# Input rows in longer runs, held loads, and LayerNorm's scaling on another engine in an attention and FFN layer

## The edit

The host lays x out as the tile in on-chip memory has it: a partition of a pair of x is one run of 2 KB (two of 1 KB before), and one of the residual's rows a run of 4 KB (four of 1 KB before). Pair 2 is sent ahead of the qk_0 weights and the mask ahead of qk_1; W_O, the residual rows and the first FFN weights are issued only once the qk_0 weights have landed. The scaling of LayerNorm moves from VectorE to ACT, as scale times x plus shift; VectorE computes the shift (SH) and, instead of POOL, the variance plus epsilon. Five identity matmuls stand ahead of the first V step. The lists of ACT and VectorE change with it.

```diff
 PE_BEFORE = [
-    ("L", 0, 0), ("L", 1, 0), ("V", 0, 0), ("L", 2, 0), ("V", 0, 1), ("L", 3, 0), ("QK", 0, 0), ("QK", 0, 1), ("QK", 0, 2),
+    ("L", 0, 0), ("L", 1, 0), ("FILL", 0, 5), ("V", 0, 0), ("L", 2, 0), ("V", 0, 1), ("L", 3, 0), ("QK", 0, 0), ("QK", 0, 1), ("QK", 0, 2),
 ACT_BEFORE = [
-    ("W", 0, 0), ("L", 0, 0), ("W", 0, 1), ("L", 1, 0), ("V", 0, 0), ("L", 2, 0), ("L", 3, 0), ("V", 0, 1), ("QK", 0, 0),
+    ("NA", 0, 0), ("NA", 1, 0), ("L", 0, 0), ("W", 0, 0), ("NA", 2, 0), ("L", 1, 0), ("W", 0, 1), ("NA", 3, 0), ("V", 0, 0),
+    ("L", 2, 0), ("L", 3, 0), ("V", 0, 1), ("QK", 0, 0), ("QK", 0, 1), ("QK", 0, 2), ("S", 0, 0), ("S", 0, 1), ("V", 0, 2),
 ACT_AFTER = [
-    ("T", 15, 5), ("SIG", 0, 0), ("AE", 15, 1), ("L", 4, 0), ("AE", 14, 1), ("UP", 0, 0), ("UP", 0, 1), ("UP", 0, 2),
+    ("T", 15, 5), ("SIG", 0, 0), ("AE", 15, 1), ("NA", 4, 0), ("L", 4, 0), ("AE", 14, 1), ("NA", 5, 0), ("UP", 0, 0),
 DVE_BEFORE = [
-    ("N", 0, 0), ("N", 1, 0), ("NA", 0, 0), ("NA", 1, 0), ("N", 2, 0), ("L", 0, 0), ("N", 3, 0), ("NA", 2, 0), ("L", 1, 0),
-    ("NA", 3, 0), ("V", 0, 0), ("L", 2, 0), ("L", 3, 0), ("V", 0, 1), ("QK", 0, 0), ("QK", 0, 1), ("QK", 0, 2), ("S", 0, 0),
+    ("N", 0, 0), ("N", 1, 0), ("SH", 0, 0), ("SH", 1, 0), ("N", 2, 0), ("L", 0, 0), ("N", 3, 0), ("SH", 2, 0), ("L", 1, 0),
+    ("SH", 3, 0), ("V", 0, 0), ("L", 2, 0), ("L", 3, 0), ("V", 0, 1), ("QK", 0, 0), ("QK", 0, 1), ("QK", 0, 2), ("S", 0, 0),
 DVE_AFTER = [
-    ("T", 15, 3), ("T", 15, 4), ("O", 14, 0), ("N", 4, 0), ("T", 15, 5), ("NA", 4, 0), ("AE", 15, 1), ("L", 4, 0),
-    ("AE", 14, 1), ("O", 15, 1), ("O", 14, 1), ("N", 5, 0), ("UP", 0, 0), ("UP", 0, 1), ("UP", 0, 2), ("NA", 5, 0),
+    ("T", 15, 3), ("T", 15, 4), ("O", 14, 0), ("N", 4, 0), ("SH", 4, 0), ("T", 15, 5), ("AE", 15, 1), ("L", 4, 0),
+    ("AE", 14, 1), ("O", 15, 1), ("O", 14, 1), ("N", 5, 0), ("SH", 5, 0), ("UP", 0, 0), ("UP", 0, 1), ("UP", 0, 2),
...
             def load_x(n):
-                sp.dma_start(x_all[:, n * LB:(n + 1) * LB, :], xk_blocks[:, n * LB:(n + 1) * LB, :]).then_inc(x_in[n], 16)
+                sp.dma_start(arena[:, n * LB * D:(n + 1) * LB * D], xk[n]).then_inc(x_in[n], 16)
...
             load_x(0)
             load_x(1)
             load_w("v", 0)
+            load_x(2)
             load_w("qk_0", 0)
-            load_x(2)
             load_x(3)
+            sp.dma_start(hidden_keys[:, S - DIAG:], mask).then_inc(mask_in, 16)
             load_w("qk_1", 0)
-            sp.dma_start(hidden_keys[:, S - DIAG:], mask).then_inc(mask_in, 16)
+
+            sp.wait_ge(w_in["qk_0"], 16)
             load_w("o", 0)
-            sp.dma_start(stream[:, :, :], xq_blocks).then_inc(xq_in, 16)
+            sp.dma_start(flat(stream), xq).then_inc(xq_in, 16)
             load_ff(ABS_OF[0])
...
             def norm_scale(n):
 
                 at = slice(LB * n, LB * (n + 1))
-                hold(ln_mv, n + 1)
-                gp.tensor_scalar(var_eps[:, at], mean_var[:, at, 1], EPS_LN, None, ALU.add).then_inc(ln_eps, 1)
                 hold(ln_eps, n + 1)
                 gp.tensor_tensor(rstd[:, at], var_eps[:, at], minus_half[:, at], ALU.pow).then_inc(ln_rstd, 1)
...
+                elif kind == "NA":
+                    x, b0 = (x_all, LB * h) if h < XN else (stream, LB * (h - XN))
+                    act.wait_ge(ln_shift, h + 1)
+                    for b in range(LB):
+                        n = LB * h + b
+                        sc.activation(normed[:, ln_blocks(h)[b], :], x[:, b0 + b, :], ACT.Identity, bias=shift[:, n:n + 1],
+                                      scale=rstd[:, n:n + 1]).then_inc(ln_normed[h], 1)
...
                     last.then_inc(ln_mv, 1)
-                elif kind == "NA":
-                    x, b0 = (x_all, LB * h) if h < XN else (stream, LB * (h - XN))
-                    at = range(LB * h, LB * (h + 1))
+                    dve.wait_ge(ln_mv, h + 1)
+                    dve.sem_inc(dve_held, 1)
+                    two = slice(at[0], at[-1] + 1)
+                    ve.tensor_scalar(var_eps[:, two], mean_var[:, two, 1], EPS_LN, None, ALU.add).then_inc(ln_eps, 1)
+                elif kind == "SH":
+                    two = slice(LB * h, LB * (h + 1))
                     dve.wait_ge(ln_rstd, h + 1)
-                    for b in range(LB):
-                        ve.tensor_scalar(normed[:, ln_blocks(h)[b], :], x[:, b0 + b, :], mean_var[:, at[b], 0:1], rstd[:, at[b]:at[b] + 1],
-                                         ALU.subtract, ALU.mult).then_inc(ln_normed[h], 1)
+                    ve.scalar_tensor_tensor(out=shift[:, two], in0=mean_var[:, two, 0], scalar=-1.0, in1=rstd[:, two],
+                                            op0=ALU.mult, op1=ALU.mult).then_inc(ln_shift, 1)
...
+                elif kind == "FILL":
+                    for _ in range(i):
+                        te.matmul(pj_ring[-1][:, 0:P], ident[:, :], ident[:, :], start=True, stop=True)
```

More of the change, by code:

```diff
@@ L201, in build @@
     ALU, ACT, AX = mybir.AluOpType, mybir.ActivationFunctionType, mybir.AxisListType
-    xk_blocks = xk.rearrange("(n p) d -> p n d", p=P)
-    xq_blocks = xq.rearrange("(n p) d -> p n d", p=P)
     out_blocks = out.rearrange("(n p) d -> p n d", p=P)
@@ L256, in build @@
         var_eps = sb("var_eps", [P, KB + QT])
+        shift = sb("shift", [P, KB + QT])
         rstd = sb("rstd", [P, KB + QT])
@@ L272, in build @@
         w_hi, w_split = sem("w_hi"), sem("w_split")
-        ln_stats, ln_mv, ln_eps, ln_rstd, ln_turned, ln_hi, ln_lo = (
-            sem(n) for n in ("ln_stats", "ln_mv", "ln_eps", "ln_rstd", "ln_turned", "ln_hi", "ln_lo"))
+        ln_stats, ln_mv, ln_eps, ln_rstd, ln_shift, ln_turned, ln_hi, ln_lo = (
+            sem(n) for n in ("ln_stats", "ln_mv", "ln_eps", "ln_rstd", "ln_shift", "ln_turned", "ln_hi", "ln_lo"))
         ln_normed = [sem(f"ln_normed_{n}") for n in range(XN + HALVES)]
@@ L958 @@
         seen = keys[None, 0:DIAG] <= np.arange(p, DIAG, SHARE)[:, None]
-        inputs.append({"xk": np.ascontiguousarray(x[b][keys]), "xq": np.ascontiguousarray(x[b][p::SHARE]),
+        xk = x[b][keys].reshape(XN, LB, P, D).transpose(0, 2, 1, 3).reshape(XN, P, LB * D)
+        xq = x[b][p::SHARE].reshape(QT, P, D).transpose(1, 0, 2).reshape(P, QT * D)
+        inputs.append({"xk": np.ascontiguousarray(xk), "xq": np.ascontiguousarray(xq),
                        "mask": np.where(seen, np.float32(0.0), np.float32(-MASKED)), **shared})
```

## The program it belongs to

```
x = x + attn(layernorm(x), W_K, W_Q, W_V, W_O)        # causal, softmax over keys / sqrt(128)
h = layernorm(x)
wq = clip(round(w / (mean(|w|) + 1e-8)), -1, 1)       # for w1, w2, w3
x = x + (sigmoid(h @ w1q.T) * (h @ w2q.T)) @ w3q.T
layernorm(x) = (x - mean) / sqrt(var + 1e-5)
```

## Baseline

| | before |
|---|---|
| median of 3 runs | 305.54 us (304.89 to 305.97) |
| profiled execution, its own time | 305.95 us |
| span of its slowest core (core 4) | 304.1 us |
| spans of the 8 cores | 300.5 to 304.1 us |
| mean granted TensorE clock of the cores | 0.977 to 1.000 (core 4: 0.977) |
| busy share PE, VectorE, ACT, POOL (core 4) | 95%, 72%, 61%, 59% |
| chain of waits: share of TensorE | 85% |
| chain of waits: share of the DMA of x | 2% |

### One profiled run, no edit

One profiled execution on the slowest core, in us unless ns is written; L12 is line 12 of the kernel. 1 busy time (PEld: TensorE's weight loads), 2 busy tenths in 40 slices (PEclk: granted clock), 3 DMA queues, 4 the chain that ended last, 5 costly groups with the idle time before them and its releaser, 6 DMA issues.

```text
span 304.1 us, 5243 instructions; the slowest of 8 cores (300.5 to 304.1 us)
## 1 busy us (share of the span) xinstructions
PE 288.2 (95%) x1762; PEld 258.2 (85%) x1762; DVE 219.2 (72%) x445; ACT 185.0 (61%) x363; POOL 179.4 (59%) x143
## 2 busy tenths in 40 slices
PE   6699996998999999999999999999999999989995
PEld 5578884877888889898988989899889889888995
DVE  4958785567686777877777778777777677576874
ACT  2346668376769575757575757576665666574362
POOL 3501316465554959696969697978889726271100
PEclk9689998699999999999999999999999999999999
DMA  6931249656763535355535344735343434300002
GB/s 152 276 98 38 58 116 186 161 172 139 194 159 81 145 85 122 113 130 181 146 104 127 106 119 127 213 114 128 81 118 89 99 76 98 78 0 3 0 2 69
DMA packets 20746, 34.23 MB, mean 113 GB/s; under 512 B 4592, under 2 KB 8176, under 8 KB 20720
## 3 DMA queue, kind: packets, MB, share of 16 engines
q1 hardware_dynamic: 20720, 33.90, 43.4%
HBM read 13.70 MB, written 0.52 MB: 47 GB/s over the span
## 4 chain that ended last, share of the span: by engine, by line
PE 85%; SPq 4%; DMA 4%; DVE 2%; ACT 2%; issue 2%; ACTq 0%; DVEq 0%
PE pj L772 40%; PE scores L772 18%; PE z_bank L883 16%; PE scores L915 4%; SPq L456 3%; DMA arena<-xk 2%; PE pj L925 2%; DMA raw_qkv<-wqkv 1%; PE scores L851 1%; PE z_bank L868 1%; PE pj L836 1%; ACT probs L606 1%; ACT k_hi L586 1%; PE scores L791 1%; ACT probsT_hi L615 0%
## 5 line engine op out<-in xcount | busy, mean ns | idle before, releaser
L534 POOL TENSOR_TENSOR probsT_lo<-arena,probsT_hi 128x1024 fp32r<-128x1024 f32 (+3 forms) x60 | 92.4, 1575 | 67.5 <-ACT probsT_hi L615 67.5
L606 ACT ACTIVATE probs<-scores,neg_max 128x256 f32<-128x256 f32 (+3 forms) x60 | 47.7, 794 | 40.2 <-DVE neg_max L706 38.9
L706 DVE CUSTOM_DVE_ANT_0 scores<-scores,hidden_keys 128x256 f32<-128x256 f32 (+1 forms) x64 | 53.0, 831 | 25.2 <-PE scores L772 25.2
L715 DVE STREAM_TRANSPOSE probs<-probs 128x256 f32<-128x256 f32 (+3 forms) x60 | 50.4, 841 | 8.8 <-ACT probs L606 8.7
L615 ACT ACTIVATE probsT_hi<-arena 128x1024 fp32r<-128x1024 f32 (+3 forms) x60 | 40.8, 739 | 0.0
L772 PE MATMUL scores<-k_hi,q_hi 128*128 128x512 f32 (+1 forms) x96 | 36.3, 378 | 3.3 <-ACT probs L606 2.0
L594 ACT ACTIVATE v_hi<-pj 128x512 fp32r<-128x512 f32 x32 | 19.1, 597 | 32.6 <-PE pj L772 32.6
L772 PE MATMUL pj<-w_v_hi,xT_hi 128*128 128x256 f32 x128 | 37.5, 293 | 1.3 <-DVE xT_lo L657 1.2
L772 PE MATMUL pj<-xT_hi,w_qk_hi 128*128 128x512 f32 x96 | 38.3, 399 | 0.0
L772 PE MATMUL pj<-xT_lo,w_qk_hi 128*128 128x512 f32 x96 | 37.7, 393 | 0.0
L772 PE MATMUL pj<-xT_hi,w_qk_lo 128*128 128x512 f32 x96 | 37.4, 390 | 0.0
(11 more groups left out here) (109 smaller groups left out, 685.8 us busy)
## 6 DMA issues: line engine op xcount, KB each, us to landing
arena<-probs SPq DMA_DIRECT2D x240, 80.0 KB, 2.1
raw_qkv<-wqkv SPq DMA_DIRECT2D x24, 256.0 KB, 3.7
raw_ff<-w SPq DMA_DIRECT2D x3, 704.0 KB, 5.0
raw_o<-wo SPq DMA_DIRECT2D x8, 256.0 KB, 3.1
raw_ff<-w SPq DMA_DIRECT2D x2, 640.0 KB, 6.9
arena<-xk SPq DMA_DIRECT2D x4, 256.0 KB, 5.5
stream<-xq SPq DMA_DIRECT2D x1, 512.0 KB, 8.8
out<-stream SPq DMA_DIRECT2D x2, 256.0 KB, 2.2
```

The lines of the kernel that those rows point to most:

```text
L534: gp.tensor_tensor(turned_probs("lo", r), cells_of(turned[h % 2], r), turned_probs("hi", r).bitcast(f32), ALU.subtract).then_inc(pl_done, 1)
L606: sc.activation(cells_of(probs[h % 2][:, :], i), by_cell(src), ACT.Exp, bias=neg_max[:, h, i:i + 1], scale=-1.0, accum_out=row).then_inc(s ...
L706: ve.tensor_tensor_reduce(out=tile, in0=tile, in1=hidden_keys[:, S - keys_of(i):], scale=1.0, scalar=LARGEST, op0=ALU.add, op1=ALU.min, ac ...
L715: ve.transpose(own, own).then_inc(tr_done, 1)
```

## A guess before measuring

TensorE is busy in 95% of the span, so only its waits at the start and between attention and FFN count: minus 1.7 us and plus 3.1 us, given as net plus 1.2 us, 306.7 us, range 304.3 to 308.4.

## On the chip

New time over old: 1.0158, so slower.

The changed kernel took 310.42 us (309.57 to 310.48, 4 runs) beside 305.23 us for the kernel before on the same chip. The ratio is 1.0158, 95% interval 1.0133 to 1.0182: slower by about 5 us.

The account below looks back on a forecast made before the run.

Parts of the forecast that it names:

- the end loses: Between attention and FFN: two added delays from the scaling of pairs 4 and 5, together plus 3.1 us.
- pair 4's scaling behind the z copy: Between attention and FFN: pair 4's transposes, copy and low part, and O of head 14, move by about 1.4 us.
- the wait for a fourth UP bank: Between attention and FFN: first sigmoid near 288.6, fourth bank wanted near 287.4, so TensorE stands still about 2 us.
- nothing behind it to absorb this: At the end: the added 3.1 us count in full, as no later slack takes them up.
- minus 1.7 us from the start: At the start: earlier x and a higher TensorE clock together save 1.7 us, allowing for cores whose clock falls.
- the third QK step's inputs: At the start: the inputs of the third QK stage come about 2 us earlier.
- the first V product: At the start: it starts near 11 us, not 11.5, with the V weights' POOL part ending near 10.8.
- The price of ACT's scaling: Pair 4's scaling between attention and FFN: two ACT instructions of about 0.38 us each.
- x for pair 2 some 1.5 to 2 us earlier: At the start: sent ahead of the qk weights in longer runs, pair 2 comes 1.5 to 2 us earlier.
- The clock at the start: From 11.5 us: five identity matmuls keep it high on most cores; at 0.50 twelve V matmuls take 1.1 us more.

## Review

### Why the prediction missed

The main cause of the measured 5 us is where LayerNorm's scaling of the last two block pairs stands in ACT's list between attention and FFN, with the fall of TensorE's clock that the waits bring. With the scaling put back on VectorE in the old places and all of the start left changed, the kernel took 305.44 us instead of 310.42, and the kernel before 305.20. With ACT kept as the engine and only the two places moved, it took 306.70 us. On the slowest core 4.4 us of the loss are waits and 1.7 us the lower clock behind them.

The forecast was plus 1.2 us, and about plus 5 was measured. Some 2.6 us of the miss were made at the end and 1.5 to 1.9 at the start.

- **That the end loses: right in mechanism, too small.** The forecast added 3.1 us: 1.4 for pair 4's scaling behind the z copy and about 2 for the wait for a fourth UP bank. From the last z copy to the last addition the kernel took 20.6 us before and 26.3 after (mean of eight cores): plus 5.7. On the slowest core the two terms measured 1.77 and 2.61 us, and a third one, 1.68, was not in the forecast. (Its terms add up to 3.4 where it says 3.1, and 3.1 less 1.7 is 1.4 where it says 1.2. Neither slip matters beside a miss of 4 us.)
- **The first step that failed: the lower clock behind these waits was put at nothing.** The forecast says that there is "nothing behind it to absorb this", but it counted the work behind the waits at full clock. TensorE, nearly idle for 2.7 us, ran the UP matmuls behind at a granted 0.52 for 3.5 us. The forecast had used the clock at the start and left it out at the end. With only pair 5's scaling moved away, the bank wait was gone and yet the time 309.93 us, as five cores fell to the lower clock behind pair 4's waits; with these waits filled by identity matmuls all cores kept 1.00 and the kernel took 308.46 us.
- **The second step that failed: minus 1.7 us from the start.** With the start changed alone the ratio to the kernel before was 1.0012 (0.9981 to 1.0042). The forecast had the third QK step's inputs about 2 us earlier; that step started 0.9 us earlier (19.93 against 20.85 on the slowest cores), and the second one 0.8 us on the mean of eight cores. ACT's scalings stand in a row with the work that releases TensorE: four of them (2.10 us) ahead of the first transposed copy and the V weights, so that these were split at 11.6 us where 10.8 was forecast and the first V product started at 11.9 instead of 11; and two more (12.47 to 13.56) ahead of pair 1's copy. The 0.8 us in turn hardly reaches the time. The mean span over all cores and runs fell by 0.2 us, from 301.7 to 301.5, and the mean of the slowest core's rose from 303.4 to 303.7. The profiles show two places where it is lost again: the end, which takes 20.9 us instead of 20.6, and the stretch around 50 us, where TensorE waits for the first head's turned probabilities and the clock falls on some cores and not on others. In the kernel before, what the DMA turned was first used 13.8 to 14.1 us behind the last transposes on all eight cores; with only the start changed it was up to 15.2 us, on the slowest core. Why is open: held loads, longer runs and the new order of the loads were not tested apart.
- **The price of ACT's scaling was too low.** The forecast took 0.38 us, the length of ACT's sigmoid. The two scalings take 1.08 to 1.09 us, 0.54 each, and the profile's mean of one is 0.59, against 0.41 on VectorE for the same pairs before. That is 0.33 us more for the two than forecast, nearly all of the 0.37 by which the first term of the end missed, and 0.6 us more for the four at the start. The Trainium skill has this in "ScalarE: Activation LUTs", section "What ACT_TABLE_LOAD costs": an ACTIVATE with immediate scale and bias takes 186 ns and 0.833 ns per element, and each per-partition operand adds about 93 ns. By that page an estimate for 256 columns with two such operands is 585 ns, and 399 ns with none; the traces have 590 to 594 and 378 to 413 ns and agree within about 5%.
- **x for pair 2 some 1.5 to 2 us earlier: right.** Its statistics started at 8.19 instead of 9.74 us on the slowest cores, and 1.5 to 2.1 us earlier on the eight.
- **The clock at the start: right in that the identity matmuls raise it.** On the slowest core it was back at 1.00 at 12.9 instead of 17 us. They did not always keep it high before that: in the changed kernel it stayed at 1.00 on five of the eight cores, with only the start changed on two. Without them the kernel with only the start changed took 1.25 us more. The Trainium skill says in "TensorE: Matmul & The Clock Gate", Part 1, that a hardware monitor sets this clock by how busy TensorE has been recently; the runs with and without identity matmuls agree, at the start and at the end.

### What to carry to other kernels

An in-order engine's list is a place in a queue: before a step moves to another engine, ask what stands behind it there and how late its own operand comes. Here one scaling that waited for a chain of additions, statistics and a power held back the sigmoids of three finished banks. And a wait of TensorE costs the wait and, on some cores, a little later a stretch at half the clock; on a program over eight cores it is enough that this hits one of them, so removing one of two such waits may bring next to nothing, and filling a wait that can't be removed is worth trying.

### What was not expected of the hardware

- Waits alike do not bring the same clock. With pair 5's scaling moved, in one and the same execution and with waits of 1.6 us and 0.6 to 1.1 us at the end on every core, three cores kept 1.00 and five fell, with end stretches of 23.3 and 24.6 to 25.5 us. It is not bound to the core: core 7 was one of the three, and in another execution of the same kernel it was the slowest, with 308.0 us at a mean clock of 0.972. In the changed kernel all eight fell: four already at 278 to 281 us, with a shorter bank wait for it (1.5 to 2.0 instead of 2.6 us), and four only behind it at 286 to 290. What decides the moment is open.
- From the start of the last transposes of head 0's probabilities to the first use of what the DMA turned of them it was 13.8 to 14.1 us on all eight cores of the kernel before. In the kernels with the start changed it was up to 16.6 us, most in the one without the identity matmuls, where it was over 14.1 us on six cores. All cores move these blocks and load 768 KB of weights about then; whether they contend with each other, or why only the changed start brings this, was not tested.
